# Splitting each expert product into two halves of four experts, in steps of their own

## The edit

The expert product of a tile is made as two items of the ring, experts 0 to 3 and experts 4 to 7, each of which starts and stops its own accumulation in its own bank. The table `Y_AT` has eight places in place of four. ScalarE copies the first half to `YOUT` and the second to `WOUT`, which the output projection also uses; so the projection's copy of a later chunk now waits until `y_added` says that the chunk before is done with both. GpSimd adds `WOUT` to `YOUT` and then `YOUT` to `XG`. Chunks 2 and 3 are as before.

```diff
--- before.py
+++ after.py
@@ -66,7 +66,7 @@
 
 
 WO_AT, XT_AT, LG_AT, LEXP_AT, MT_AT = (2, 1), (4, 1), (4, 3), (4, 6), (5, 3)
-Y_AT = ((6, 2), (6, 4), (7, 0), (7, 2))
+Y_AT = ((6, 2), (6, 3), (6, 4), (6, 5), (6, 6), (7, 0), (7, 2), (7, 3))
 FEW_FROM, STAT_FROM, LESS_FROM, ROUTE_FROM = (1, 0), (3, 1), (4, 9), (4, 13)
 STAT_OPS, LESS_OPS, ROUTE_OPS = 7, 2, 8
 GATE_FROM, GATE_OPS = 4, 12
@@ -107,7 +107,7 @@
     for name, at in (("wo", WO_AT), ("xt", XT_AT), ("lg", LG_AT), ("mt", MT_AT)):
         if (r, s) == at:
             return name, c
-    return ("y", TPC * c + Y_AT.index((r, s))) if (r, s) in Y_AT and c < NCH - 2 else None
+    return ("y", 2 * TPC * c + Y_AT.index((r, s))) if (r, s) in Y_AT and c < NCH - 2 else None
 
 
 def step_before(v, s):
@@ -256,6 +256,7 @@
             sem, ("max_full", "max_taken", "negmax_done", "split_op", "shift_split"))
         odd_shift, hilo_cleared, max_hi, max_lo, turned = map(sem, ("odd_shift", "hilo_cleared", "max_hi", "max_lo", "turned"))
         shift_in = [sem(f"shift_in{n}") for n in range(2)]
+        y_paired = sem("y_paired")
         ring_full, ring_taken, pv_step, sums_out, sums_saved = map(
             sem, ("ring_full", "ring_taken", "pv_step", "sums_out", "sums_saved"))
         few_loaded, few_sum, few_rec, few_saved, v_loaded, v_sum, recip_loaded, norm_done = map(
@@ -733,15 +734,17 @@
                 nc.tensor.transpose(bank[0:TPC * NE, 0:P], MASK[:, chunk_tiles(c), :].rearrange("p t e -> p (t e)"),
                                     ident).then_inc(ring_full, 1)
 
-            def experts(n):
-
-                if n == 0:
+            def experts(m):
+
+                n, half = divmod(m, 2)
+                if m == 0:
                     pe.wait_ge(we_done, 1)
-                pe.wait_ge(hm_done, n + 1)
-                bank = bank_free(("y", n))
-                for e in range(NE):
+                if half == 0:
+                    pe.wait_ge(hm_done, n + 1)
+                bank = bank_free(("y", m))
+                for e in range(half * NE // 2, (half + 1) * NE // 2):
                     mm = nc.tensor.matmul(bank[:, 0:P], HM[:, n % TPC, e, :], WE[:, e, :],
-                                          start=(e == 0), stop=(e == NE - 1))
+                                          start=(e % (NE // 2) == 0), stop=(e % (NE // 2) == NE // 2 - 1))
                 mm.then_inc(ring_full, 1)
 
             def last_experts(s):
@@ -1059,6 +1062,8 @@
 
             def wo_out(c):
                 bank = full(("wo", c))
+                if c >= 1:
+                    act.wait_ge(y_added, c if c < NCH - 1 else NCH - 2)
                 nc.scalar.copy(WOUT[:, :, :], bank.rearrange("p (t d) -> p t d", d=P)).then_inc(ring_taken, 1)
 
             def shifted_h(c):
@@ -1080,11 +1085,12 @@
                 bank = full(("mt", c))
                 nc.scalar.copy(MT[:, :], bank[0:TPC * NE, 0:P]).then_inc(ring_taken, 1)
 
-            def experts_out(n):
-                bank = full(("y", n))
+            def experts_out(m):
+                n, half = divmod(m, 2)
+                bank = full(("y", m))
                 if n >= TPC and n % TPC == 0:
                     act.wait_ge(y_added, n // TPC)
-                nc.scalar.copy(YOUT[:, n % TPC, :], bank[:, 0:P]).then_inc(ring_taken, 1)
+                nc.scalar.copy((YOUT, WOUT)[half][:, n % TPC, :], bank[:, 0:P]).then_inc(ring_taken, 1)
 
             def item(name, n):
                 if name == "wo":
@@ -1600,7 +1606,9 @@
 
             def add_experts(c):
                 if c < NCH - 2:
-                    pool.wait_ge(ring_taken, ring.place["y", TPC * c + TPC - 1] + 1)
+                    pool.wait_ge(ring_taken, ring.place["y", 2 * TPC * (c + 1) - 1] + 1)
+                    nc.gpsimd.tensor_tensor(YOUT[:, :, :], YOUT[:, :, :], WOUT[:, :, :], ALU.add).then_inc(y_paired, 1)
+                    pool.wait_ge(y_paired, c + 1)
                 else:
                     pool.wait_ge(last_y_out, 1)
                 pool.wait_ge(x1_done, c + 1)
```

## The program it belongs to

```python
x = L0_attn_x                                   # (1, 2048, 128)
h = _layernorm(x) * (1 + ca) + sa
x = x + ga * attention(h, Wq, bq, Wk, bk, Wv, bv, Wo, bo)   # rope, 16 heads, softmax
h = _layernorm(x) * (1 + cb) + sb
logits = h @ gate_w.T
_, topk_idx = top_k(softmax(logits), 2)
# each token goes through its two experts, with weight 1 each
for e in range(8):
    out += where(e in topk_idx, h, 0) @ w_up[e] @ w_down[e]
x = x + gb * out
```

## The kernel as it stood

| | before |
|---|---|
| median of 3 runs | 784.08 us (783.88 to 784.68) |
| profiled execution, its own time | 784.5 us |
| its span in the trace | 782.7 us |
| TensorE matmul busy | 762.3 us (97%) |
| VectorE busy | 668.4 us (85%) |
| ScalarE busy | 591.5 us (76%) |
| GpSimd busy | 111.3 us (14%) |
| chain that ended last | PE 65%, DVE 26%, issue 6% |
| granted TensorE clock, mean | 0.994 |
| L743 (`experts`), busy | 16.4 us, 128 matmuls |
| L1087 (copy to `YOUT`), busy | 2.1 us, 8 copies |

### One profiled run, no edit

How to read it: one execution, slowest core, us unless ns; L and a number is a source line. 1 busy time by engine, 2 the same in 40 slices (tenths; PEclk the granted TensorE clock), 3 DMA queues, 4 the chain that set the end, 5 groups by cost and what they waited for, 6 DMA issues and landing times.

```text
span 782.7 us, 12404 instructions
## 1 busy us (share of the span) xinstructions
PE 762.3 (97%) x4621; PEld 353.9 (45%) x4621; DVE 668.4 (85%) x842; ACT 591.5 (76%) x1165; POOL 111.3 (14%) x133
## 2 busy tenths in 40 slices
PE   8999999999999999999999999999999999999987
PEld 4564444444444444445544444445544444444443
DVE  8889999999999899897799899897799989899046
ACT  5548888888888788786688788786688878788752
POOL 5560120000000002021000002003000002004012
PEclk9999999999999999999999999999999999999997
DMA  9633111100002000010002000020001000011010
GB/s 345 252 92 115 47 51 53 50 22 21 21 22 62 18 16 16 21 75 22 21 28 57 18 21 22 22 75 21 14 24 52 28 15 14 14 36 49 15 62 14
DMA packets 17986, 38.02 MB, mean 49 GB/s; under 512 B 3982, under 2 KB 4862, under 8 KB 16766
## 3 DMA queue, kind: packets, MB, share of 16 engines
q1 hardware_dynamic: 17494, 36.10, 13.8%
q10 hardware_dynamic: 432, 1.13, 0.4%
HBM read 23.47 MB, written 13.62 MB: 47 GB/s over the span
## 4 chain that ended last, share of the span: by engine, by line
PE 65%; DVE 26%; issue 6%; POOL 1%; ACT 1%; DMA 1%; DVEq 0%; POOLq 0%; ACTq 0%
PE XB L703 22%; PE EB L678 20%; DVE TOPS L1250 18%; PE MB L655 15%; PE EB L743 2%; DVE TURNED L1273 2%; PE MB L756 1%; PE EB L635 1%; DVE NEGMAX L1257 1%; DMA XG<-x 1%; POOL MBC L1497 1%; PE XB L576 1%; DVE XG L1428 1%; DVE PR L1207 1%; PE EB L527 0%
## 5 line engine op out<-in xcount | busy, mean ns | idle before, releaser
L1250 DVE TENSOR_REDUCE TOPS<-MB 128x2 f32<-128x1024 f32 x512 | 605.5, 1216 | 74.7 <-PE MB L655 72.9
L1052 ACT ACTIVATE PR<-EB 128x512 f32<-128x512 f32 x1024 | 536.2, 601 | 115.0 <-PE EB L678 112.6
L703 PE MATMUL XB<-PR,VV 128*16 128x512 f32 x2048 | 269.2, 597 | 0.7 <-ACT PR L1052 0.7
L678 PE MATMUL EB<-QP,KR 35*128 35x512 f32 x768 | 218.3, 472 | 0.5
L678 PEld LDWEIGHTS EB<-QP,KR 35*128 35x128 f32 x768 | 106.0, 187 | 185.0 <-ACT PR L1052 177.7
L655 PE MATMUL MB<-KR,QP 33*128 33x512 f32 x768 | 168.8, 491 | 5.2 <-DVE TOPS L1250 3.1
L655 PEld LDWEIGHTS MB<-KR,QP 33*128 33x128 f32 x768 | 117.7, 307 | 40.3 <-DVE TOPS L1250 38.5
L1528 POOL TENSOR_TENSOR HILO<-NEGMAX,HILO 128x8 fp32r<-128x8 f32 x31 | 6.6, 214 | 580.1 <-DVE HILO L1264 580.1
L678 PE MATMUL EB<-QP,K 35*128 35x512 f32 (+1 forms) x256 | 71.4, 466 | 0.0
L678 PEld LDWEIGHTS EB<-QP,K 35*128 35x128 f32 (+1 forms) x256 | 36.1, 188 | 63.0 <-ACT PR L1052 62.8
L703 PEld LDWEIGHTS XB<-PR,VV 128*16 128x16 f32 x2048 | 33.4, 94 | 64.4 <-ACT PR L1052 41.0
(11 more groups left out here) (191 smaller groups left out, 314.0 us busy)
## 6 DMA issues: line engine op xcount, KB each, us to landing
attn_sums<-AS SPq DMA_DIRECT2D x31, 256.0 KB
QP<-q_parts SPq DMA_DIRECT2D x124, 32.0 KB
KR<-k_parts SPq DMA_DIRECT2D x24, 128.0 KB
MBC<-masks SPq DMA_DIRECT2D x3, 1024.0 KB, 4.6
EARLY<-rope SPq DMA_DIRECT2D x4, 512.0 KB, 9.2
EARLY<-w_up SPq DMA_DIRECT2D x1, 2048.0 KB, 13.8
EARLY<-w_down SPq DMA_DIRECT2D x1, 2048.0 KB, 18.6
k_parts<-PART SPq DMA_DIRECT2D x4, 512.0 KB, 4.3
```

What stands on the lines that cost most here:

```text
L678: nc.tensor.matmul(bank, keys(v % NP)[at, tile * P:(tile + 1) * P], QP[at, v % NP, :], start=True, stop=True).then_inc(ring_full, 1)
L703: mm = nc.tensor.matmul(XB[32 * j:32 * j + VW, :], VV[:, q, 2 * s + e, col:col + VW], PR[:, s % 2, j, :], start=(s == 0), stop=(s == STEPS ...
L1052: nc.scalar.activation(PR[:, s % 2, j, :], bank, ACT.Exp, scale=SCALE).then_inc(ring_taken, 1)
L1250: nc.vector.tensor_reduce(TOPS[:, w % 2, :, t, n], MB[:, 2 * (f % 2):2 * (f % 2) + 2, :], AX.X, ALU.max).then_inc(max_taken, 1)
```

## Forecast, written ahead of the run

The prediction took TensorE's pace to bound the kernel around the change. Matmuls, copies and GpSimd additions each added 0 and VectorE's slack gave -0.1 us, so 784.1 - 0.1 = 784.0 us, between 783.4 and 785.1.

## Measured

Change in run time: +0.18%.

The changed kernel takes 785.62 us (median of 29 runs) against 784.17 us for the kernel before (median of 30 runs): a ratio of 1.0018, 95% interval 1.0012 to 1.0024. It is slower by 1.45 us. Three executions of the changed kernel took 927.5 to 927.7 us at a granted clock of 0.78, and one of the kernel before took 925.1 us; the ratio compares the others. The profiled execution has a span of 783.2 us and a time of 784.98 us, somewhat under the median; single spans differ by more than half a microsecond in how they begin and end, so the steps of the main loop are compared here and not the spans.

What follows compares the result with a forecast made beforehand.

Steps and rivals of the forecast that it cites:

- the price of half a product: TensorE, main loop: a whole expert product adds 1.98 us to its step, no more than its matmuls; a half about 0.99 us.
- the term for the matmuls: TensorE: 8 items of 1.98 us become 16 of about 0.99 us, both 15.8 us, so 0 added.
- The copies: ScalarE: 8 new copies of 0.27 us, 2.1 us in all, fall into the gap before the exponential; cost 0.
- GpSimd: Two additions of about 1.28 us beside the one it had, after a chunk's last product, delay nothing; cost 0.
- VectorE's slack: VectorE's 2.31 us wait, spread over twice as many steps, hides more small reductions: -0.1 us over both chunks.
- The rival way to a slower time: Each of 8 additional items delays the following scores by its 0.27 us copy: 786.3 us; slower by over 0.2% had chance 0.07.

## Review

### Why the prediction of 784.0 us was 1.6 us too low

The time was forecast at 784.0 us, between 783.4 and 785.1, and came out at 785.62 us (ratio 1.0018, interval 1.0012 to 1.0024).

**What failed: the price of half a product.** The prediction took the whole product's 1.98 us, called it "no more than its own matmuls", and halved it to "about 0.99". A half costs 1.09 us. The 1.98 us were 16 passes of 0.112 us and 0.19 us that a run of passes costs whatever its length. So the term for the matmuls, set at 0, is 8 more runs x 0.19 us = +1.5 us, which leaves nothing of the measured 1.45 us to explain. With both halves kept as separate items, copies and additions, but placed one right behind the other in the same step, the kernel took 784.09 us against 784.00 us for the kernel before on the same chip. With each product in four parts it took 789.24 us, and with two products in one run the trace shows 3.77 us in place of 2 x 1.98. Four lengths lie on the line: 4, 8, 16 and 32 passes cost 0.64, 1.09, 1.98 and 3.77 us.

**What the fixed part is.** It consists of two gaps in the starts. Inside a run an fp32 pass starts 0.112 us after the one before it; the second pass starts 0.21 us after the first, and the next score 0.21 us after the last pass: 0.10 us at the beginning and 0.09 us at the end. It depends on the rows that the run uses. Idle fp32 products of 128 x 128 over all 128 rows, put in the same place, showed the same 0.19 us beside their passes; the same products over the 64 rows that the next score in the program also uses showed none, at the same 0.112 us for a pass. With 64 rows the gap behind the first pass stays, but one of the two following scores starts before the run's last two passes, and so the end gives back what the beginning costs. Over all rows no score starts inside the run.

The Trainium skill says in TensorEngine Tiling (Array Packing), under Key Properties: "Changing tiling mode (not just tile) drains the TensorE".
In bf16 over 128 rows the fixed part was 0.10 us: 0.01 us at the beginning and the same 0.09 us at the end. So the end costs the same in both types and the beginning does not. Why the beginning costs 0.10 us in fp32 is not shown: the first pass's record there begins together with the load of its weights and is 0.10 us longer than the others (0.38 and 0.28 us), but in bf16, where a load takes 98 ns against 188 ns, it is only 0.01 us longer.

**The sign that was there to be read.** In the kernel before, the last unit of the loop already made its experts in halves, eight passes between two scores, with no ring item and no copy behind each half. The next score started 1.09 us after the first pass there, and not 0.99. One such row beside the 1.98 us gives the fixed part.

**The copies: right.** The prediction gave ScalarE's 8 more copies of 0.27 us a cost of 0, as they fall into a gap before the exponential, and that holds: the exponential behind a copy has the same 0.16 us of idle time before it as before the change. With the copies cut to one column (0.16 us) and the added GpSimd addition left out the kernel took 785.72 us, no less than with them. It holds only while ScalarE has that gap: with each product in four parts, the step in which it also copies a unit's sums was 0.15 us too long.

**GpSimd: right.** The prediction gave the added additions a cost of 0. There is one more of 1.28 us for each chunk, the trace shows nothing that waited for the pair, and no step of the loop behind it is longer.

**VectorE's slack: it gave nothing.** The prediction took off 0.1 us because VectorE's idle time, spread over more steps, could hide more of its small reductions. That gain does not show. From the first score to the next block of value products it took 1.61 us in a plain step, behind a whole product and behind a half, though VectorE had been idle for about 0.24, 2.31 and 1.42 us before its reduction there; the rest of a step is the value products and the expert passes on TensorE. The steps with expert passes account for all of the difference.

**The rival way to a slower time.** It said that a product cannot be entered and left for free, priced that at 0.27 us for each added item, through its copy, and came to 786.3 us. The thought was right and the price was taken from the wrong engine: the added runs cost 0.19 us each on TensorE, and nothing through their copies.

### What to carry to other kernels

The cost of a block of matmuls on a bound TensorE is a line, not a proportion: take it from two lengths of the same block before a term is halved or doubled. Splitting such a block over steps costs the fixed part once for each extra visit (0.19 us here for fp32 over 128 rows before scores over 35 rows), while splitting it in place, over two banks and two accumulations, costs TensorE nothing. A filler over the half of the rows that the next product in the program uses had no fixed part here, down to 4 passes.

### What the runs showed of the hardware

- A run of fp32 passes of 128 x 128 over all rows, before scores over 35 rows: 0.19 us + 0.112 us for each pass, for 4 to 32 passes; over 64 rows, 0.00 us + 0.112 us, for 4 to 16. Half the rows make a pass no shorter.
- The 0.19 us are 0.10 us between the first pass and the second and 0.09 us between the last pass and the score. They are the same behind value products and behind scores.
- Behind passes over 64 rows, one of the two following scores started before the last two passes of the run, though it comes after them in the program.
- The same over 128 rows in bf16, for 8 and 16 passes: 0.10 us + 0.056 us for each pass. The fixed part is not one number; its end was 0.09 us in both types, its beginning 0.10 us in fp32 and 0.01 us in bf16.
- A new accumulation, another PSUM bank and a semaphore between two passes cost nothing: sixteen passes in two items took 1.98 us as in one.
